# Layer-norm opening on eight Trainium2 cores: twelve tiles normalised on Pool, two column groups per tile for tiles 4 to 7, loads reordered

## Chip, cores and metric

The kernel runs on the 8 cores of one Trainium2 chip, one batch element on each, with no exchange between them. The time is device microseconds of the slowest core. Engines are named as in the profile: PE is TensorE, DVE VectorE, ACT ScalarE, POOL GpSimd (Pool), SP SyncE, which issues most DMAs.

## What is computed

The reference, cut to what matters here (eight batch elements of 4096 tokens by 1024):

```python
x = x + attn(layernorm(x))
x = x + ffn(layernorm(x))

def attn(x):
    normed = (x - mu) * rsqrt(var + LN_EPS) * ln_g + ln_b
    h = silu(normed @ W_hidden + b_hidden)
    v, gate = h[..., :2048], h[..., 2048:]
    qk = silu(normed @ W_qk + b_qk)
    q = qk * os_gamma[0] + os_beta[0]
    k = qk * os_gamma[1] + os_beta[1]
    sim = einsum('bid,biD->bdD', q, k) / seq_len
    out = v * sum(softmax(sim), axis=-1)[:, None, :] * gate
    return out @ W_out + b_out + x
```

The layer norm inside follows the outer one; the kernel folds both into one normalisation. ffn is two matrix products with ternary weights and a GELU between them. The change touches only the first stage: layer norm of x, and qk.

## The kernel before

The tokens are 32 tiles of 128 rows. Stage one computes qk, 4096 by 2048, and keeps it in SBUF. Later stages are the Gram matrix of qk with its softmax, the hidden and output projections, and the feed-forward pair.

In stage one the 2048 columns of W_qk are four **column groups** of 512. A group's weights arrive as four pieces p of two 128-row chunks each (`load_w`, 0.5 MB in f32, into ten staging slots) and are cast to bf16, even pieces on ScalarE, odd ones on Pool (`cast_w`; `wait_wcast` waits for them). A tile t is loaded (`load_xin`), VectorE takes its statistics (`stats`, lines 866 to 876), Pool raises the variance to the power -1/2 (`powers`, line 463), and VectorE normalises it to bf16 (`norm`, line 884) into one of two buffers `xn[t % 2]`. Tiles 0 to 7 are transposed on TensorE (`transposes`, eight 128 by 128 blocks, line 555) into PSUM, and evicted with scale and shift by ScalarE and VectorE (`evict_T`; tiles 0 to 3 half each, 4 and 5 on ScalarE, 6 and 7 on VectorE). From tile 8 on the normalised tile is stored to DRAM (`store_xn`), four tiles are read back with DMA transposes (`load_raw(G)`, G = t // 4), and VectorE scales and shifts them (`scale_shift(G)`, line 900). A tile's buffer in `xn` is free when its transposes or its store are done; tile 9 to 12 and later loads reuse three buffers `xin`, so each waits for the normalisation of the tile three back in that buffer.

`project(t, n, b, pieces)` (line 576) multiplies tile t with group n into PSUM bank b, eight matmuls of 512 columns (two a piece). The bank holds the bias first: from a one-row matmul (`bias`, line 559) in the opening, from ScalarE's copy (`preset`) later. ScalarE then applies SiLU (`silu`, line 756). The work is numbered in **units** of four products: units 0 to 7 are group 0 on tiles 0 to 3, group 0 on tiles 4 to 7, group 1 on tiles 0 to 3, and so on; from unit 8 on, unit u is tile u with all four groups. Banks 0 to 3 belong to even units and 4 to 7 to odd ones; a preset of unit u + 2 follows the SiLU of unit u. Pool adds qk over the tiles into column sums (`colsum`, `colsums_first` for tiles 0 to 7), four adds of 1.2 us a tile. These are wanted behind the first row of the Gram matrix (`gram`, line 624).

The order on each engine's queue is written out by hand, and each queue runs in order: an instruction that waits holds up all behind it. On Pool before:

```python
powers(0, 3)
cast_w(0, 1)
...
powers(10, 12)
colsums_first(0)
cast_w(3, 1)
cast_w(3, 3)
powers(12, 14)
colsums_first(1)
powers(14, 15)
colsums_first(2)
powers(15, 17)
```

## Time and profile before

| | us |
|---|---|
| median of 3 runs | 2086.91 (2085.35 to 2087.02) |
| the profiled execution | 2082.39 |
| its span, core 6 (slowest) | 2080.6 |
| spans of the other cores | 2069.4 to 2076.4 |
| PE busy | 2035.7 (98%) |
| DVE, ACT, POOL busy | 723.1, 678.1, 440.6 |

The span runs from the first to the last instruction of the slowest core; the execution's own time is 1.8 us longer. Times in the rows are microseconds from the span's start, durations in the views by line nanoseconds. A row of a timeline merges equal instructions in a row: start, length, engine, line, operation, destination and sources, count, and in brackets the idle time before it and who ended it. Some matmul records are missing, so counts of PE fall a few per cent short.

### The profile page before, as it was taken

To read this page: it belongs to the slowest core of one execution; us is meant where nothing else is said; L and a number is where in the kernel's file an instruction comes from. 1 tells how busy PE (TensorE), PEld (TensorE's weight loads), DVE (VectorE), ACT (ScalarE), POOL (GpSimd) and SP (SyncE) were. 2 spreads that over 40 slices of the span, in tenths; PEclk is the share of its full clock that TensorE was granted. 3 is DMA by queue.
4 is the path that set the end of the run, shared out by engine and by line. 5 is a ranking of instruction groups with operands and counts; after the bars stand their busy time and mean duration, and the time that the engine had idled before them with its cause. 6 is when DMAs were issued, how large, how long until landed. Compare 5 with 4: busy or idle time off the path is not lost.

```text
span 2080.6 us, 26284 instructions; the slowest of 8 cores (2069.4 to 2080.6 us)
## 1 busy us (share of the span) xinstructions
PE 2035.7 (98%) x9545; PEld 947.5 (46%) x9710; DVE 723.1 (35%) x885; ACT 678.1 (33%) x1021; POOL 440.6 (21%) x347
## 2 busy tenths in 40 slices
PE   5999999999999999999999999999999999999999
PEld 2444445556444444444444444444444444444444
DVE  5664223468656666566666400000000000000001
ACT  5766506774712213123132140303121221213030
POOL 1878800002351523514325110000000000000000
PEclk9999999999999999999999999999999999999999
DMA  9665125896945455445454591111120202020101
GB/s 302 188 206 168 48 84 168 222 247 91 209 146 162 154 175 187 152 157 185 166 190 118 191 298 62 41 51 51 41 61 32 71 21 81 13 89 1 61 1 41
DMA packets 141725, 256.66 MB, mean 123 GB/s; under 512 B 70048, under 2 KB 70176, under 8 KB 139424
## 3 DMA queue, kind: packets, MB, share of 16 engines
q1 hardware_dynamic: 134656, 242.39, 36.4%
q0 software_dynamic: 6944, 12.59, 4.1%
q8 instruction: 80, 1.31, 0.3%
q14 instruction: 45, 0.37, 0.1%
HBM read 179.44 MB, written 73.40 MB: 122 GB/s over the span
## 4 chain that ended last, share of the span: by engine, by line
PE 88%; DMA 6%; DVE 3%; issue 2%; POOL 0%; SPq 0%; ACT 0%; DVEq 0%; POOLq 0%; ACTq 0%
PE psum L728 21%; PE psum L712 21%; PE psum L679 13%; PE psum L624 11%; PE psum L576 10%; PE psum L697 10%; DMA qin<-w 3%; DMA wout<-wout 2%; DVE qout L1016 1%; DVE qout L1013 1%; PE psum L629 1%; DMA whid<-whid 1%; POOL wout L507 0%; DVE bst L869 0%; SPq L367 0%
## 5 line engine op out<-in xcount | busy, mean ns | idle before, releaser
L679 PE MATMUL psum<-nTr,whid 128*128 128x512 bf16 x2007 | 441.5, 379 | 4.2 <-ACT v L835 1.9
L728 PE MATMUL psum<-w2s,h 128*128 128x512 bf16 x2008 | 441.2, 379 | 2.1
L712 PE MATMUL psum<-yTr,w1s 128*128 128x512 bf16 x2006 | 441.1, 379 | 2.2
L854 ACT ACTIVATE h<-psum,pp_sb 128x512 bf16<-128x512 f32 x256 | 175.8, 687 | 650.6 <-PE psum L712 650.6
L1090 DVE TENSOR_TENSOR xr<-psum,xr 128x512 f32<-128x512 f32 x64 | 44.2, 691 | 833.4 <-PE psum L728 833.4
L679 PEld LDWEIGHTS psum<-nTr,whid 128*128 128x128 bf16 x2048 | 200.1, 98 | 243.7 <-issue 2.8
L728 PEld LDWEIGHTS psum<-w2s,h 128*128 128x128 bf16 x2048 | 200.4, 98 | 241.6
L712 PEld LDWEIGHTS psum<-yTr,w1s 128*128 128x128 bf16 x2048 | 200.4, 98 | 241.6
L624 PE MATMUL psum<-qk 128*128 128x512 bf16 (+3 forms) x1280 | 239.9, 349 | 0.9 <-DVE gsb L932 0.9
L697 PE MATMUL psum<-wout,A 128*128 128x512 bf16 x1003 | 225.1, 383 | 9.6 <-DVE A L1005 5.1
L576 PE MATMUL psum<-wqk_sb,nTw 128*128 128x512 bf16 x878 | 197.5, 384 | 2.9 <-DVE nTw L893 1.6
L835 ACT ACTIVATE v<-psum,pp_sb 128x512 bf16<-128x512 f32 x128 | 87.9, 686 | 332.3 <-PE psum L679 322.4
L1005 DVE SCALAR_TENSOR_TENSOR A<-v,s_sb,gate 128x512 bf16<-128x512 bf16 x128 | 146.4, 1145 | 111.9 <-ACT gate L835 111.5
L624 PEld LDWEIGHTS psum<-qk 128*128 128x128 bf16 x1280 | 120.4, 98 | 115.4 <-issue 3.9
L697 PEld LDWEIGHTS psum<-wout,A 128*128 128x128 bf16 x1024 | 100.9, 99 | 132.5 <-issue 14.7
L454 POOL TENSOR_TENSOR ssum<-qk,ssum 128x512 f32<-128x512 bf16 x120 | 142.1, 1211 | 8.3 <-ACT qk L756 4.9
L576 PEld LDWEIGHTS psum<-wqk_sb,nTw 128*128 128x128 bf16 x896 | 87.9, 99 | 108.8 <-issue 6.7
L835 ACT ACTIVATE gate<-psum,pp_sb 128x512 bf16<-128x512 f32 x128 | 87.9, 687 | 113.2 <-PE psum L679 113.1
L518 POOL TENSOR_TENSOR pw<-pw,nhalf 128x1 f32<-128x1 f32 x32 | 30.6, 956 | 389.7 <-DVE pw L1026 389.7
L756 ACT ACTIVATE qk<-psum 128x512 bf16<-128x512 f32 x128 | 76.0, 594 | 57.2 <-PE psum L576 55.7
L1016 DVE SCALAR_TENSOR_TENSOR qout<-qin,thr,qout 128x1024 bf16<-128x1024 f32 x64 | 82.2, 1285 | 7.0 <-DVE qout L1013 0.5
L514 POOL TENSOR_TENSOR xr<-xr,boutb 128x1024 f32<-128x1024 f32 x32 | 78.6, 2455 | 4.7
(83 smaller groups left out, 1027.7 us busy)
## 6 DMA issues: line engine op xcount, KB each, us to landing
wabs<-w SPq DMA_DIRECT2D x64, 512.0 KB, 6.0
qin<-w SPq DMA_DIRECT2D x64, 512.0 KB, 3.9
xr<-x SPq DMA_DIRECT2D x32, 512.0 KB, 6.4
x_h<-xr SPq DMA_DIRECT2D x32, 512.0 KB, 3.2
xr<-x_h SPq DMA_DIRECT2D x32, 512.0 KB, 3.3
out<-xr SPq DMA_DIRECT2D x31, 512.0 KB, 2.6
xin<-x SPq DMA_DIRECT2D x26, 512.0 KB, 4.9
wstage<-wqk SPq DMA_DIRECT2D x16, 512.0 KB, 19.3
```

The lines of the kernel that those rows point to most:

```text
L454: e.tensor_tensor(out=part, in0=qk[:, 4 * n:4 * n + 4, t, :], in1=part, op=ALU.add).then_inc(g_S, 1)
L514: e.tensor_tensor(out=xr[T % 6], in0=xr[T % 6], in1=boutb, op=ALU.add).then_inc(g_r1, 1)
L576: mm = e.matmul(bank(b), nTc(t // 4, c)[:, i * 128:(i + 1) * 128], wqk[:, n * 4096 + c * 512:n * 4096 + (c + 1) * 512], start=False, stop= ...
L624: mm = e.matmul(bank(4 * (r % 2) + b, lo * 128, 512 - lo * 128), qk[:, r, t, :], qk[:, 4 * b + lo:4 * b + 4, t, :], start=(t == 0), stop=( ...
L679: mm = e.matmul(bank(HBANK[ug % 5]), whid[u][:, c * 128:(c + 1) * 128], nTr[g % 2][:, c * 512:(c + 1) * 512], start=(c == 0), stop=(c == 7))
L697: mm = e.matmul(bank(4 + uo % 3), A[j][:, rows(i)], wout[j][:, n * 512:(n + 1) * 512], start=(j == 0), stop=(j == 15))
L712: mm = e.matmul(bank(uf % 4), w1s[j][:, c * 128:(c + 1) * 128], yTr[g % 2][:, c * 512:(c + 1) * 512], start=(c == 0), stop=(c == 7))
L728: mm = e.matmul(bank(4 + uo % 3), h1[j][:, rows(i)], w2s[j][:, n * 512:(n + 1) * 512], start=(j == 0), stop=(j == 31))
L835: e.activation(out=vgt[(ug // 2) % 2][hv], in_=bank(HBANK[ug % 5]), func=AF.Silu, bias=bhid[:, 16 * hv + jj:16 * hv + jj + 1]).then_inc(a_ ...
L854: e.activation(out=h1[j], in_=bank(uf % 4), func=AF.Gelu, bias=fb1[:, j:j + 1]).then_inc(a_g, 1)
L1005: e.scalar_tensor_tensor(out=A[jj], in0=vgt[i % 2][0], scalar=s_sb[:, jj:jj + 1], in1=vgt[i % 2][1], op0=ALU.mult, op1=ALU.mult).then_inc( ...
L1016: e.scalar_tensor_tensor(out=qout[k % 2], in0=qin[k % 2], scalar=hi, in1=qout[k % 2], op0=ALU.is_gt, op1=ALU.subtract).then_inc(v_q, 1)
```

## The change

- Pool normalises tiles 0 to 11 itself (`norms`, counted in `g_xn`), right behind the power of each; VectorE keeps the statistics and normalises from tile 12 on. `wait_xn` waits for the one or the other.
- Units 0 to 7 take a new order (`UNIT`): group 0 on tiles 0 to 3, group 1 on tiles 0 to 3, then tiles 4 to 7 with groups 0 and 1, each tile with both in turn (units 2 and 3 interleaved); then group 2 on 0 to 3 and 4 to 7, group 3 likewise. Tiles 4 to 7 are transposed into banks 0 to 3, and ScalarE evicts 4 and 6, VectorE 5 and 7.
- SP issues the loads in another order: two pieces of group 0 ahead of tile 2, group 1 around tile 4, tiles 5 to 11 ahead of groups 2 and 3.
- On VectorE the first statistics go ahead of the casts of the identity and the scale; `stats(4..7)`, the evictions of tiles 5 and 7, and `stats(8..12)` follow each other. On Pool the last two weight casts and the powers of tiles 12 and 13 go ahead of the first column sums.

```diff
+    def wait_xn(e, t):
+
+        if t < 12:
+            e.wait_ge(g_xn, t + 1)
+        else:
+            e.wait_ge(v_xn, t - 11)
+
+
+    UNIT = [(0, 0), (0, 1), (4, 0), (4, 1), (0, 2), (4, 2), (0, 3), (4, 3)]
+
+    def part(u, k):
+
+        return (UNIT[u][0] + k, UNIT[u][1]) if u < 8 else (u, k)
+
+    def nproj(t, n):
+
+        if t >= 8:
+            return 4 * t + n + 1
+        u, k = UNIT.index((t // 4 * 4, n)), t % 4
+        return 2 * k + u + 7 if u in (2, 3) else 4 * u + k + 1
+
+    def presets(u, k):
+
+        if u == 3:
+            return k + 1
+        return 2 * k + u + 1 if u in (4, 5) else 4 * u + k - 11
...
         load_xin(0)
         e.dma_start(out=identf, in_=iden_d).then_inc(ld_id, 16)
         e.dma_start(out=pp, in_=pp_d).then_inc(ld_pp, 16)
-        for t in range(1, 4):
+        load_xin(1)
+        load_w(0, (0, 1))
+        load_xin(2)
+        load_xin(3)
+        load_w(0, (2, 3))
+        load_w(1, (0, 1))
+        load_xin(4)
+        load_w(1, (2, 3))
+        for t in range(5, 12):
             load_xin(t)
-        load_w(0)
-        for t in range(4, 8):
-            load_xin(t)
-        for n in range(1, 4):
-            load_w(n)
-        for t in range(8, 12):
-            load_xin(t)
+        load_w(2, range(4))
+        load_w(3, range(4))
...
-        powers(0, 3)
+        def norms(first, last):
+            for t in range(first, last):
+                powers(t, t + 1)
+                e.wait_ge(g_pw, t + 1)
+                if 2 <= t < 10:
+                    e.wait_ge(p_tr, t - 1)
+                elif t >= 10:
+                    e.wait_ge(st_xn[t % 2], 16 * ((t - 8) // 2))
+                e.tensor_scalar(out=xn[t % 2], in0=xbuf(t), scalar1=mv[:, 2 * t:2 * t + 1],
+                                scalar2=pr[:, t:t + 1], op0=ALU.subtract, op1=ALU.mult).then_inc(g_xn, 1)
+
+        norms(0, 2)
         cast_w(0, 1)
-        powers(3, 4)
+        norms(2, 4)
         cast_w(0, 3)
-        powers(4, 8)
         cast_w(1, 1)
+        norms(4, 5)
         cast_w(1, 3)
-        powers(8, 10)
+        norms(5, 9)
         cast_w(2, 1)
+        norms(9, 10)
         cast_w(2, 3)
-        powers(10, 12)
-        colsums_first(0)
+        norms(10, 12)
         cast_w(3, 1)
         cast_w(3, 3)
         powers(12, 14)
+        colsums_first(0)
         colsums_first(1)
...
         def transposes(t):
-            e.wait_ge(v_xn, t + 1)
+            wait_xn(e, t)
             if t < 2:
                 e.wait_ge(a_bq, 2 * t + 2)
+            elif t < 4:
+                wait_nT(t - 2)
             else:
-
-                wait_nT(t - 2 if t < 4 else t // 2)
+                e.wait_ge(a_silu, t - 3)
             for c in range(8):
                 dst = bankT(4 + 2 * (t % 2) + c // 4)[:, (c % 4) * 128:(c % 4 + 1) * 128] if t < 4 else \
-                    bankT(t)[:, c * 128:(c + 1) * 128]
+                    bankT(t - 4)[:, c * 128:(c + 1) * 128]
                 mm = e.transpose(dst, xn[t % 2][:, c * 128:(c + 1) * 128], identb)
             mm.then_inc(p_tr, 1)
...
-            elif t < 6:
-                e.wait_ge(a_nT, 8 * t - 8)
             elif t < 8:
-                e.wait_ge(v_nT, 8 * t - 24)
+                e.wait_ge(v_nT if t % 2 else a_nT, 8 * (t // 2) + 8)
...
+        def first(p, i):
+            wait_nT(i)
+            wait_wcast(e, 0, p)
+            project(i, 0, i, [p])
+
+        transposes(0)
+        first(0, 0)
+        first(1, 0)
+        transposes(1)
+        first(0, 1)
+        first(1, 1)
+        transposes(2)
+        first(2, 0)
+        first(2, 1)
+        transposes(3)
+        for p in range(3):
+            first(p, 2)
+        for i in range(3):
+            first(3, i)
         for p in range(4):
-            wait_wcast(e, 0, p)
+            first(p, 3)
+        wait_nT(3)
+        for i in range(4):
+            bias(4 + i, 1)
+        for p in range(4):
+            wait_wcast(e, 1, p)
             for i in range(4):
-                if p == 0:
-                    if i == 2:
-                        transposes(3)
-                    wait_nT(i)
-                project(i, 0, i, [p])
-            if p > 0:
-                transposes(3 + p)
-        transposes(7)
+                project(i, 1, 4 + i, [p])
+            if p == 2:
+                transposes(4)
         for i in range(4):
             wait_nT(4 + i)
-            bias(4 + i)
-            project(4 + i, 0, 4 + i, range(4))
-        for u in range(2, 8):
-            n, h = u // 2, u % 2
+            bias(i, 0)
+            project(4 + i, 0, i, range(4))
+            if i == 0:
+                transposes(5)
+            e.wait_ge(a_pre, presets(3, i))
+            project(4 + i, 1, 4 + i, range(4))
+            if i == 0:
+                transposes(6)
+                transposes(7)
+        for u in range(4, 8):
+            n = UNIT[u][1]
             for p in range(4):
                 wait_wcast(e, n, p)
                 for i in range(4):
                     if p == 0:
-                        e.wait_ge(a_pre, 4 * u + i - 7)
-                    project(4 * h + i, n, 4 * h + i, [p])
+                        e.wait_ge(a_pre, presets(u, i))
+                    project(UNIT[u][0] + i, n, 4 * (u % 2) + i, [p])
...
         cast_w(0, 2)
         evict_T(2)
         evict_T(3)
-        evict_T(4)
-        evict_T(5)
         cast_w(1, 0)
         for k in range(4):
             silu(0, k)
-            e.wait_ge(a_silu, k + 1)
-            preset(2, k)
         cast_w(1, 2)
-        for u in range(1, NT):
+        evict_T(4)
+
+        def silu_and_preset(u, k, next_u):
+            silu(u, k)
+            e.wait_ge(a_silu, nproj(*part(u, k)))
+            preset(next_u, k)
+
+        for k in range(3):
+            silu_and_preset(1, k, 3)
+        evict_T(6)
+        silu_and_preset(1, 3, 3)
+        for k in range(4):
+            silu_and_preset(2, k, 4)
+            silu_and_preset(3, k, 5)
+            if k in (1, 2):
+                cast_w(2, 2 * k - 2)
+        for u in range(4, NT):
             if u == 16:
                 e.wait_ge(g_wqk, 8)
-                e.wait_ge(v_xn, 9)
+                e.wait_ge(g_xn, 9)
                 e.wait_ge(st_nT[2], 32)
             for k in range(4):
-                silu(u, k)
                 if u + 2 < NT:
-                    e.wait_ge(a_silu, 4 * u + k + 1)
-                    preset(u + 2, k)
-            if u in (1, 3):
-                cast_w(u // 2 + 2, 0)
-                cast_w(u // 2 + 2, 2)
+                    silu_and_preset(u, k, u + 2)
+                else:
+                    silu(u, k)
+            if u == 4:
+                cast_w(3, 0)
+                cast_w(3, 2)
...
         stats(0)
-        norm(0)
-        for t in range(1, 8):
+        e.wait_ge(ld_id, 16)
+        e.tensor_copy(identb, identf).then_inc(v_set, 1)
+        e.wait_ge(ld_pp, 16)
+        e.tensor_scalar(out=lngs, in0=lng, scalar1=(1.0 + EPS) ** -0.5, scalar2=None, op0=ALU.mult).then_inc(v_set, 1)
+        stats(1)
+        evict_T(0)
+        evict_T(1)
+        stats(2)
+        stats(3)
+        evict_T(2)
+        evict_T(3)
+        for t in range(4, 8):
             stats(t)
-            if t < 5:
-                evict_T(t - 1)
-            norm(t)
-        evict_T(6)
+        evict_T(5)
         evict_T(7)
-        stats(8)
-        for t in range(8, NT):
-            if t % 4 == 2 and t >= 14:
+        for t in range(8, 13):
+            stats(t)
+        for t in range(12, NT):
+            if t % 4 == 2:
                 scale_shift(t // 4 - 1)
             if t + 1 < NT:
                 stats(t + 1)

```

How this moves instructions. TensorE, from the first transposes on (L555 or L598 are transposes, L576 or L619 projections, L559 or L602 biases; xn_49 and xn_50 are the two buffers, nTw_51 tiles 0 to 3). Before:

```order
L555 MATMUL psum<-identb,xn_49 128x128 x8
L555 MATMUL psum<-identb,xn_50 128x128 x8
L555 MATMUL psum<-identb,xn_49 128x128 x8
L576 MATMUL psum<-wqk_sb,nTw_51 128x512 x4
L555 MATMUL psum<-identb,xn_50 128x128 x8
L576 MATMUL psum<-wqk_sb,nTw_51 128x512 x12
L555 MATMUL psum<-identb,xn_49 128x128 x8
```

Changed:

```order
L598 MATMUL psum<-identb,xn_49 128x128 x8
L619 MATMUL psum<-wqk_sb,nTw_51 128x512 x4
L598 MATMUL psum<-identb,xn_50 128x128 x8
L619 MATMUL psum<-wqk_sb,nTw_51 128x512 x4
L598 MATMUL psum<-identb,xn_49 128x128 x8
L619 MATMUL psum<-wqk_sb,nTw_51 128x512 x4
L598 MATMUL psum<-identb,xn_50 128x128 x8
L619 MATMUL psum<-wqk_sb,nTw_51 128x512 x20
```

Projections now stand between the transposes of tiles 0, 1, 2 and 3. Pool, from the cast of the last odd piece of group 1 to the first column sums (L463 or L493 are powers, L504 normalisations, L450 or L480 the first column sum of a group). Before:

```order
L440 CAST wqk_sb<-wstage_60 128x1024 [waits ld_wqk7]
L463 TENSOR_TENSOR pr<-mv,nhalf 128x1 [waits v_st] x2
L440 CAST wqk_sb<-wstage_62 128x1024 [waits ld_wqk9]
L440 CAST wqk_sb<-wstage_54 128x1024 [waits ld_wqk1]
L463 TENSOR_TENSOR pr<-mv,nhalf 128x1 [waits v_st] x2
L450 TENSOR_TENSOR ssum<-qk 128x512 [waits a_silu]
```

Changed, from the normalisation of tile 8 on:

```order
L504 TENSOR_SCALAR xn_49<-xstage_68,mv,pr 128x1024 [waits g_pw,p_tr]
L471 CAST wqk_sb<-wstage_62 128x1024 [waits ld_wqk9]
L493 TENSOR_TENSOR pr<-mv,nhalf 128x1 [waits v_st]
L504 TENSOR_SCALAR xn_50<-xin_46,mv,pr 128x1024 [waits g_pw,p_tr]
L471 CAST wqk_sb<-wstage_54 128x1024 [waits ld_wqk1]
L493 TENSOR_TENSOR pr<-mv,nhalf 128x1 [waits v_st]
L504 TENSOR_SCALAR xn_49<-xin_47,mv,pr 128x1024 [waits g_pw,st_xn0]
L493 TENSOR_TENSOR pr<-mv,nhalf 128x1 [waits v_st]
L504 TENSOR_SCALAR xn_50<-xin_48,mv,pr 128x1024 [waits g_pw,st_xn1]
L471 CAST wqk_sb<-wstage_56 128x1024 [waits ld_wqk3]
L471 CAST wqk_sb<-wstage_58 128x1024 [waits ld_wqk5]
L493 TENSOR_TENSOR pr<-mv,nhalf 128x1 [waits v_st] x2
```

Pool now waits for the stores of tiles 8 and 9 (`st_xn0`, `st_xn1`) and for the statistics of tile 13 ahead of its first column sum.

ScalarE, from the eviction of tile 6 to the last preset of unit 4 (L807 evicts, L824 is SiLU, L818 the preset behind it, L813 a cast). Changed:

```order
L807 ACTIVATE nTw_52<-psum,pp_sb,lngs 128x128 x8
L824 ACTIVATE qk<-psum 128x4x128
L818 ACTIVATE psum<-bqkb 128x512
...
L813 ACTIVATE wqk_sb<-wstage_61 128x1024
L824 ACTIVATE qk<-psum 128x4x128
L818 ACTIVATE psum<-bqkb 128x512
...
L813 ACTIVATE wqk_sb<-wstage_53 128x1024
L824 ACTIVATE qk<-psum 128x4x128
L818 ACTIVATE psum<-bqkb 128x512
```

Where lines are left out such pairs repeat: five pairs to the first cast, two to the second, and the pair behind it is the one that unit 4's last tile waits for. Before, the evictions of tiles 4 and 5 stood together ahead of all SiLUs.

## Rows read from the trace of the kernel before

**Rows 1.** The page, chain that ended last: share of the span by engine

```profile
PE 88%; DMA 6%; DVE 3%; issue 2%; POOL 0%; SPq 0%; ACT 0%; DVEq 0%; POOLq 0%; ACTq 0%
```

**Rows 2.** Timeline, core 6, TensorE (start us, us, engine, line, operation)

```profile
20.41 1.91 PE L576 MATMUL psum<-wqk_sb,nTw 128*128 128x512 bf16 x4
...
38.26 0.61 PE L555 MATMUL psum<-identb,xn 128*128 128x128 bf16 x8 [3.39 <-DVE nTw L893]
...
39.34 3.19 PE L576 MATMUL psum<-wqk_sb,nTw 128*128 128x512 bf16 x7 [0.16 <-issue]
...
47.20 43.34 PE L576 MATMUL psum<-wqk_sb,nTw 128*128 128x512 bf16 x196
...
90.38 4.91 PE L576 MATMUL psum<-wqk_sb,nTs 128*128 128x512 bf16 x22
```

**Rows 3.** Timeline, core 6, TensorE: tile 12, and the first gram row

```profile
118.00 32.32 PE L576 MATMUL psum<-wqk_sb,nTw 128*128 128x512 bf16 x146
...
256.14 19.16 PE L624 MATMUL psum<-qk 128*128 128x512 bf16 x88
```

**Rows 4.** Timelines of cores 5 and 4, TensorE, tile 12; waits of core 1

```profile
116.49 33.83 PE L576 MATMUL psum<-wqk_sb,nTw 128*128 128x512 bf16 x156
...
122.45 27.79 PE L576 MATMUL psum<-wqk_sb,nTw 128*128 128x512 bf16 x128
...
PE psum L576 <- DVE nTs L900: 3.3, 1, 3.3
```

**Rows 5.** Timeline, core 6, VectorE: evictions, statistics, normalisation, scaling

```profile
37.82 4.11 DVE L893 TENSOR_SCALAR nTw<-psum,lngs,pp_sb 128x128 bf16<-128x128 bf16 x16
...
49.73 1.29 DVE L869 BATCH_NORM_STATS2 bst<-xstage 128x6 f32<-128x512 f32 x2 [7.80 <-DMA xstage<-x]
...
92.64 0.81 DVE L884 TENSOR_SCALAR xn<-xin,mv,pr 128x1024 bf16<-128x1024 f32 x1
...
109.13 2.67 DVE L900 TENSOR_SCALAR nTw<-nTw,lngs,pp_sb 128x512 bf16<-128x512 bf16 x8 [4.56 <-DMA nTw<-xn_h]
...
132.83 5.25 DVE L900 TENSOR_SCALAR nTw<-nTw,lngs,pp_sb 128x512 bf16<-128x512 bf16 x8 [4.86 <-DMA nTw<-xn_h]
```

**Rows 6.** Stretches, core 6: busy of each engine, granted clock, DMA share, GB/s

```profile
40.00:44.00 4.00, 4.00 (x13) 1.22 (x12) 1.93 (x8) 3.73 (x7) 0.00 (x0) 0.66 1.00 349
```

**Rows 7.** Timeline, core 6, ScalarE: cast, evictions of tiles 4 and 5, SiLU, preset

```profile
14.69 1.06 ACT L745 ACTIVATE wqk_sb<-wstage 128x1024 bf16<-128x1024 f32 x1
...
30.59 5.68 ACT L739 ACTIVATE nTw<-psum,pp_sb,lngs 128x128 bf16<-128x128 bf16 x16 [4.63 <-PE psum L555]
...
38.33 0.58 ACT L756 ACTIVATE qk<-psum 128x512 bf16<-128x512 f32 x1
...
39.54 0.58 ACT L756 ACTIVATE qk<-psum 128x512 bf16<-128x512 f32 x1
```

**Rows 8.** Timeline, core 6, Pool; line 511: duration ns min/median/max

```profile
51.73 0.55 POOL L463 TENSOR_TENSOR pr<-mv,nhalf 128x1 f32<-128x1 f32 x1 [12.94 <-DVE mv L875]
...
59.58 1.69 POOL L450 TENSOR_TENSOR ssum<-qk 128x512 f32<-128x512 bf16 x1
...
91.83 0.55 POOL L463 TENSOR_TENSOR pr<-mv,nhalf 128x1 f32<-128x1 f32 x1
...
257.19 1.16 POOL L454 TENSOR_TENSOR ssum<-qk,ssum 128x512 f32<-128x512 bf16 x1 [0.57 <-ACT qk L756]
...
L511 POOL TENSOR_SCALAR xr<-xr,a,c x32: 1187/1631/1697, 563.8 to 1134.2; 128x1024 f32<-128x1024 f32 x32
```

**Rows 9.** Timeline, core 6, SP; DMA issues, us from issue to landing (last)

```profile
97.01 10.26 SPq L262 DMA_TRANSPOSE nTw<-xn_h  x8
...
nT_h<-nTw SPq DMA_DIRECT2D x2, 1024.0 KB, 15.9
...
xn_h<-xn SPq DMA_DIRECT2D x10, 256.0 KB, 3.6
...
xin<-x SPq DMA_DIRECT2D x15, 512.0 KB, 5.2
```

48 lines of the change are left out of this document (20 added, 28 removed).

## The prediction

> **What bounds the kernel.** I read the page's chain of waits first: 88% of it is matrix work on TensorE [rows 1], so a change in the opening is worth what it moves TensorE's start of dense work, and no more. Next the TensorE timeline of core 6, the slowest. Its first projections start at 20.41 us, with short runs and waits between; after the last transposes at 38.26 it multiplies almost without a break, the last tile of unit 1 starting at 47.20 (unit 1 is done at 48.9) [rows 2]. From tile 12 at 118.00 to the first gram matmul at 256.14 lie 640 matmuls, 0.2158 us each, 1.73 us for eight, with no wait [rows 3]. So what counts is when tile 8 (90.38) and tile 12 (118.00) start. The same stretch takes 138.1 us on all cores, but they enter it at different times: core 5 at 116.49, core 4 at 122.45, mean of eight 119.9; the late cores wait for tile 8, as core 1 does 3.3 us for VectorE's scaled tiles [rows 4]. I count a gain as 1 to 1 from there to the end: later stages start from TensorE events.
>
> The VectorE timeline shows why the opening is slow: statistics (1.29 us, then two small steps), normalisation (0.81 to 1.2) and evictions are one chain on it until 41.9, and then it waits 7.8 us, until 49.73, for tile 8, whose load stands behind twelve weight pieces [rows 5]. The DMA engines are full in this time (share 1.00, 349 GB/s from 40 to 44 us) [rows 6], so a load of 0.52 MB costs them about 1.5 us and order matters.
>
> **The change, part by part, on core 6.** Low clock: 0.43 us a matmul, as four of them show at 20.41; high: 0.216 [rows 2].
>
> Opening. Bias matmuls and tile 0's transposes move by 0.2 us at most (they waited for the identity, then for the bias copies). ScalarE's first weight cast, behind its eviction of tile 0, moves by the same and runs from 14.5 (before 14.69) to 15.5 [rows 7]; the second weight piece now lands ahead of tile 2 and Pool casts it by 14.5. So the first projections start at 15.6, not 20.4. But tile 1's transposes now stand behind them in TensorE's queue (17.4 to 18.4), tile 1 is evicted at 19.9, its four matmuls end at 21.8, and VectorE starts the statistics of tile 2 only at 19.6, after that eviction. Statistics take 2.0 us to Pool's power (49.73 to 51.73), the power 0.55 [rows 5, 8]; the normalisation on Pool is new. Nearest row: Pool's TENSOR_SCALAR over 128x1024 takes 1.19 us at least, 1.63 median, 1.70 at most [rows 8]. I take 1.25, near the minimum, since here it writes two bytes an element where that row writes four; bounds 1.19 and 1.70. A rule of the Trainium skill speaks against the move: "Trainium Architecture — The Big Picture" (the five engines, in one table) says that streaming elementwise work is twice as slow on GpSimd as on VectorE, which would be an estimated 1.6 us; by it the sum below would end 1.1 us later. The row's minimum speaks for less, its median agrees.
>
> So tile 2's transposes come at 23.5, tile 3's at 26.3, then 20 matmuls, some five at the low clock: unit 0 done at 32.2. Unit 1 (group 1 on tiles 0 to 3, whose pieces and casts are there by 34) takes four biases 0.9, 24 matmuls 5.2, tile 4's transposes 0.45 (to 38.8), eight more 1.7: done at 40.5 against 48.9 before. ScalarE's eviction of tile 4 takes 2.8 us for eight (half of 5.68 for 16) [rows 7], so TensorE waits from 40.5 to 41.9. Then tile 4 twice with the transposes of tile 5 between, and tiles 6 and 7 at 46.1 to 47.0.
>
> Here ScalarE sets the end. From 46.8 it has to evict tile 6 (2.7), then eight pairs of SiLU and preset at 1.21 each (38.33 to 39.54), and two casts of 1.0 [rows 7] before the preset that the fourth tile of unit 4 wants: 14.4 us, 61.2. TensorE is there at 59.9 and waits 1.3. Then 26 matmuls (5.6) and three units of 6.9: tile 8 starts at 87.6 (before 90.38), tile 12 could at 115.2 (before 118.0). That is **2.8 us** on core 6.
>
> Behind it: the third group (tiles 12 to 15). Tile 8's statistics now stand behind the evictions of tiles 5 and 7 on VectorE (2.06 each, by 16 in 4.11 [rows 5]), which wait for the transposes at 47.0: they start at 49.2, and Pool normalises tile 8 by 53.1. Then cast, tile 9, cast, power: 57.6. The normalisation of tile 10 wants tile 8's store landed (median 3.6 us from issue; I take 4.5, as the 1 MB store of the transposed tiles goes just ahead) [rows 9]: 57.8 to 59.1. Tile 13's load can only then be issued (59.7; 5 us to landing, rows 9) and its statistics reach Pool at 66.7. Pool's powers of tiles 12 and 13 now stand ahead of the first column sums, so these start at 67.2; before they started at 59.58. From there to the power of tile 15 Pool took 32.25 us (91.83) [rows 8], 3.1 of it two casts and two powers that now lie ahead: 29.2 remain, 96.4. Tile 15 is normalised at 97.2, not at 92.64. Before, 19.2 us went from there (store, SP's eight DMA transposes issued from 97.01, the scaling) to the end of the scaling at 111.8 [rows 5, 9]. So the group is ready at 116.4, against 115.2 when TensorE wants it: TensorE waits 1.2 and starts tile 12 at **116.5**, 1.5 us earlier than before. The SP queue: twelve weight pieces moved behind the x tiles cost nothing, group 2's first piece landing by about 40 and wanted at 61; tile 9 to 11 loads wait for normalisations that are long done.
>
> Later groups: scaling ends follow each other in about 26.3 us (111.8, 138.1), TensorE takes 27.6 a group, so no further wait. Pool's last column sum, at 257.19 before, ends under 264; it is wanted behind the 128 matmuls of the first gram row, 27.6 us after 254.6 [rows 8, 3].
>
> **Sum.** Core 6 gains 1.5 us, the mean of the eight cores 119.9 less 116.5, 3.4. The time is that of the slowest, and which it is is settled later. I take halfway: 2.4. Against the profiled execution that is 2082.4 to 2080.0; the median of the runs shown stands 4.5 above it, 2086.9, and with the same difference 2084.5. About 0.2% (4.2 us) is what a measurement of this kernel can tell from no change.
>
> **Rivals.** (a) **Pool is not late.** If the stores and tile 13's load land a microsecond each ahead of what I took (rows 9) and the column sums run at 1.16 us without VectorE beside them, the third group is ready by 115 and the opening sets tile 12 to 115.2: 2.8 us on core 6, 4.7 in the mean, 7.2 on core 4. Time 2082.2. For it: VectorE has less to do. Against it: the first column sums wait for tile 13 in any case. (b) **The clock falls in the wait at 40.5.** After the wait that ended at 38.26 the granted clock of 40 to 44 us was 0.66, between its levels 1.2 and 2.4 GHz, and seven matmuls took 3.19 us in place of 1.5 [rows 2, 6]; cores 1, 2 and 5 had the same wait and did not pay. Here it would push everything behind by 1.7: tile 12 at 118.2, even on core 6, 1.7 in the mean; 2086.1. (c) **The store of tile 8 lands late, and it is slower.** It stands in the queue right behind the transposed tiles' store; before, those took a median of 15.9 us to land, in a full queue [rows 9]. If tile 8's store lands with it (66), the normalisation of tile 10 moves by 8.2 us, and with it tile 13, the column sums, and the third group: tile 12 at 124.7, 6.7 later on core 6, 4.8 in the mean. Time 2092.7. It decides from 5.7 us of delay on. Against it: by count of bytes the weights have landed by 52, so the 1 MB should take about 3 us at the rate of rows 6. A slower Pool (1.70 a tile) adds 1.4 and only feeds (b) or (c).
>
> **Chances.** Forecast 0.50, (a) 0.22, (b) 0.15, (c) 0.13. Faster by over 0.2% means under 2082.7: most of (a), and a little of the forecast where the slowest core is one of the late ones, 0.24. Slower is (c), 0.13; within 0.2%, 0.63. The range leaves out most of (c) and the best end of (a): 2080.0 to 2089.0.
>
> **What would show it.** Right: first projection near 15.6; units 0 and 1 done near 40.5; a wait of about 1 us at 60 for ScalarE's presets; Pool's first column sum near 67; tile 8 at 87.6 and a short wait for VectorE's scaled tiles before tile 12 near 116.5 on all cores, which now stand closer together. Wrong: Pool's normalisation above 1.7 us, the first column sum before 63 or after 71, or a wait at tile 16 or later.

## The result, and the profile after

The change makes the kernel slower. The median of five runs is 2124.45 us (2100.67 to 2202.11), that of before, measured beside it, 2086.91 (2085.34 to 2087.45, five runs); the ratio is 1.0125, with a 95% interval of 1.0091 to 1.0159. It is taken over the three fastest of the five runs; in two of these some cores ran at a mean granted clock of 0.98, and the one without, 2100.67 us, is 0.7% above before. The median is outside the range of the prediction (2080.0 to 2089.0), and on the side to which it gave 0.13.

Two things lie in the 37.5 us. One is the change's own: in the profiled execution the spans of cores 0 to 3 are 2088.5 to 2099.2, all at a granted clock over 0.99, which is 19 us above the 2069.4 to 2080.6 of before at both ends; and the one run of the five in which all eight cores had 0.993 or 0.994 took 2100.67, 14 us above the median of before. The other is the clock: the profiled execution of the change has, on its cores 4 to 7, a stretch at a granted clock of 0.81, up to 160 us long, which costs a core up to 30 us, and core 5, the slowest, is one of them.

The page of the changed kernel, core 5 (its span, then the busy time by engine, the chain by engine and by line):

```profile
span 2122.9 us, 26476 instructions; the slowest of 8 cores (2088.5 to 2122.9 us)
...
PE 2071.6 (98%) x9714; PEld 954.3 (45%) x9714; DVE 706.2 (33%) x873; ACT 675.8 (32%) x1017; POOL 484.9 (23%) x359
...
PE 89%; DMA 5%; DVE 2%; POOL 2%; issue 1%; SPq 1%; ACT 0%; DVEq 0%; POOLq 0%; ACTq 0%
PE psum L796 21%; PE psum L780 21%; PE psum L747 15%; PE psum L692 11%; PE psum L765 10%; PE psum L619 9%; DMA wout<-wout 2%; DMA qin<-w 2%; POOL xn L504 1%; PE psum L697 1%; DVE qout L1096 0%; DMA whid<-whid 0%; SPq L290 0%; DVE qout L1093 0%; DVE nTs L972 0%
```

The chain is what it was [rows 1], 88 and now 89% of TensorE, but `POOL xn L504`, Pool's normalisation, now stands in it with 1% (0.9% where the chain is listed piece by piece, 19 us). The instructions by source line, that line on core 5 (durations in ns, least, median, most):

```profile
L504 POOL TENSOR_SCALAR xn<-xin,mv,pr x6: 3783/3784/3787, 8.3 to 77.2; 128x1024 bf16<-128x1024 f32 x6
L504 POOL TENSOR_SCALAR xn<-xstage,mv,pr x6: 3783/3784/3785, 28.2 to 61.6; 128x1024 bf16<-128x1024 f32 x6
```

That is the result in two rows. The prediction took 1.25 us, with 1.70 as the dearest [rows 8]; each of the twelve takes 3.78, within 4 ns. On VectorE the same pair of operations on the same shapes takes 0.81 at its least.

The timeline of TensorE of the changed kernel, core 5:

```profile
16.08 1.01 PE L619 MATMUL psum<-wqk_sb,nTw 128*128 128x512 bf16 x2 [2.69 <-ACT wqk_sb L813]
...
18.56 1.06 PE L598 MATMUL psum<-identb,xn 128*128 128x128 bf16 x8
21.59 1.87 PE L619 MATMUL psum<-wqk_sb,nTw 128*128 128x512 bf16 x4 [1.96 <-ACT nTw L807]
27.79 1.01 PE L598 MATMUL psum<-identb,xn 128*128 128x128 bf16 x8 [4.34 <-POOL xn L504]
...
32.31 0.61 PE L598 MATMUL psum<-identb,xn 128*128 128x128 bf16 x8 [1.80 <-POOL xn L504]
...
47.08 0.37 PE L602 MATMUL psum<-bqkb,onesb 1*128 1x512 bf16 x1 [1.42 <-ACT nTw L807]
...
55.60 1.01 PE L598 MATMUL psum<-identb,xn 128*128 128x128 bf16 x8 [3.69 <-ACT qk L824]
...
57.08 5.83 PE L619 MATMUL psum<-wqk_sb,nTw 128*128 128x512 bf16 x16
...
63.16 3.63 PE L619 MATMUL psum<-wqk_sb,nTw 128*128 128x512 bf16 x16
...
67.04 31.25 PE L619 MATMUL psum<-wqk_sb,nTw 128*128 128x512 bf16 x144
110.78 30.45 PE L619 MATMUL psum<-wqk_sb,nTs 128*128 128x512 bf16 x128 [12.49 <-DVE nTs L972]
141.06 4.26 PE L619 MATMUL psum<-wqk_sb,nTw 128*128 128x512 bf16 x19
```

The first projections come when they were forecast (16.08; 15.6 was said), well ahead of the 20.41 of [rows 2]. From tile 2 on, TensorE stands behind Pool: at 27.79, at 32.31, and at 55.60 for tile 7. That last wait is put down to a SiLU of ScalarE, but Pool's normalisation of tile 7 (next view) ends 0.25 us before it does (51.56 and 3.79 make 55.35). This wait of 3.69 us also costs clock: from 55 to 62 us the mean granted clock is 0.53, and the 16 matmuls of 57.08 take 5.83 us where the 16 of 63.16 take 3.63. All of cores 0 to 5 have such a fall at this wait. Then the long one: TensorE is through with all tiles that it has at 98.29, and waits 12.49 us for the scaled tiles 8 to 11. Before, this core started tile 8 at 88.86.

Who is late for tile 8 is in Pool's and VectorE's timelines, core 5 again:

```profile
51.56 3.79 POOL L504 TENSOR_SCALAR xn<-xstage,mv,pr 128x1024 bf16<-128x1024 f32 x1 [0.24 <-POOL pr L493]
60.82 0.56 POOL L493 TENSOR_TENSOR pr<-mv,nhalf 128x1 f32<-128x1 f32 x1 [5.47 <-DVE mv L950]
61.61 3.78 POOL L504 TENSOR_SCALAR xn<-xstage,mv,pr 128x1024 bf16<-128x1024 f32 x1 [0.24 <-POOL pr L493]
...
67.15 3.78 POOL L504 TENSOR_SCALAR xn<-xin,mv,pr 128x1024 bf16<-128x1024 f32 x1 [0.24 <-POOL pr L493]
...
72.69 3.79 POOL L504 TENSOR_SCALAR xn<-xin,mv,pr 128x1024 bf16<-128x1024 f32 x1 [0.24 <-POOL pr L493]
...
77.25 3.78 POOL L504 TENSOR_SCALAR xn<-xin,mv,pr 128x1024 bf16<-128x1024 f32 x1 [0.24 <-POOL pr L493]
80.98 2.02 POOL L471 CAST wqk_sb<-wstage 128x1024 bf16<-128x1024 f32 x2
...
85.05 1.15 POOL L480 TENSOR_TENSOR ssum<-qk 128x512 f32<-128x512 bf16 x1
```

```profile
56.79 2.11 DVE L965 TENSOR_SCALAR nTw<-psum,lngs,pp_sb 128x128 bf16<-128x128 bf16 x8 [4.77 <-PE psum L598]
58.82 1.27 DVE L944 BATCH_NORM_STATS2 bst<-xstage 128x6 f32<-128x512 f32 x2
...
102.24 8.28 DVE L972 TENSOR_SCALAR nTs<-nTs,lngs,pp_sb 128x512 bf16<-128x512 bf16 x8 [12.71 <-DMA nTs<-xn_h]
```

Read in order it is a loop through four engines. Tile 7 is normalised late (to 55.35), so transposed late, so evicted late by VectorE (56.79), and the statistics of tile 8 stand behind that eviction (58.82, where 49.2 was forecast). Then Pool takes four tiles at 3.78 each with powers and casts between them, until 81.03; the tiles are stored, eight DMA transposes are issued over 11.55 us from 84.77, and VectorE's eight scalings run from 102.24 to 110.5, each behind its transpose. From the last normalisation to TensorE's start lie 29.7 us of store, transposes and scaling. On the six cores 0 to 5 the wait before tile 8 is 8.7 to 13.3 us.

The windows of core 5 (us, busy time by engine with counts, granted clock, DMA share, GB/s) show what the wait costs besides itself, and where this core loses more:

```profile
98.00:111.00 13.00, 0.51 (x3) 0.14 (x2) 8.76 (x9) 3.73 (x7) 11.71 (x12) 0.67 0.46 124
111.00:121.00 10.00, 10.00 (x36) 3.93 (x35) 6.65 (x15) 4.00 (x7) 7.92 (x8) 0.74 0.89 265
121.00:131.00 10.00, 10.00 (x48) 4.58 (x47) 2.58 (x6) 6.83 (x13) 6.14 (x6) 1.00 0.54 107
...
1500.00:2010.00 510.00, 510.00 (x2365) 231.22 (x2363) 27.16 (x40) 95.49 (x139) 0.00 (x0) 1.00 0.15 48
2010.00:2123.00 113.00, 109.72 (x419) 45.24 (x416) 5.54 (x8) 14.43 (x21) 0.00 (x0) 0.81 0.05 19
```

After the wait the granted clock is 0.74 for ten microseconds, between its levels of 1.2 and 2.4 GHz: 36 matmuls in place of 48. Tiles 8 to 11 take 30.3 us from 110.78, not 27.6. And from 2010 to the end the clock is 0.81, which costs 0.19 of 113 us, 21 us; without it this core would have ended near 2101 (an estimate), close to the run of 2100.67.

So the sum on core 5, from the opening to the first Gram matmul (254.6 before, 279.2 now), is 9.4 us of later opening (98.29 less 88.86; 2.2 of it the slower matmuls of 57.08), 12.5 of wait and 2.7 of clock: 24.6. The mean over cores 0 to 5 is 277.0, against 257.7 for the eight cores before: 19 us.

### The profile page after: what moved, and what is told of

It is laid out like the page before. It is cut to its first block, busy times and chain, and to the rows that moved or that the text cites. A ratio compares the mean times of both kernels' runs of the same rounds, so it can differ in the third digit from the quotient of the medians.

```text
span 2122.9 us, 26476 instructions; the slowest of 8 cores (2088.5 to 2122.9 us)
## 1 busy us (share of the span) xinstructions
PE 2071.6 (98%) x9714; PEld 954.3 (45%) x9714; DVE 706.2 (33%) x873; ACT 675.8 (32%) x1017; POOL 484.9 (23%) x359
## 4 chain that ended last, share of the span: by engine, by line
PE 89%; DMA 5%; DVE 2%; POOL 2%; issue 1%; SPq 1%; ACT 0%; DVEq 0%; POOLq 0%; ACTq 0%
PE psum L796 21%; PE psum L780 21%; PE psum L747 15%; PE psum L692 11%; PE psum L765 10%; PE psum L619 9%; DMA wout<-wout 2%; DMA qin<-w 2%; POOL xn L504 1%; PE psum L697 1%; DVE qout L1096 0%; DMA whid<-whid 0%; SPq L290 0%; DVE qout L1093 0%; DVE nTs L972 0%
## 5 line engine op out<-in xcount | busy, mean ns | idle before, releaser
L796 PE MATMUL psum<-w2s,h 128*128 128x512 bf16 x2048 | 455.3, 386 | 0.0
L780 PE MATMUL psum<-yTr,w1s 128*128 128x512 bf16 x2048 | 450.8, 383 | 0.0
L619 PE MATMUL psum<-wqk_sb,nTw 128*128 128x512 bf16 x896 | 200.3, 385 | 5.3 <-ACT wqk_sb L813 2.7
L619 PEld LDWEIGHTS psum<-wqk_sb,nTw 128*128 128x128 bf16 x896 | 87.7, 99 | 113.4 <-issue 12.3
L824 ACT ACTIVATE qk<-psum 128x512 bf16<-128x512 f32 x128 | 76.0, 596 | 72.0 <-PE psum L619 71.8
```

What stands on the lines that cost most here:

```text
L619: mm = e.matmul(bank(b), nTc(t // 4, c)[:, i * 128:(i + 1) * 128], wqk[:, n * 4096 + c * 512:n * 4096 + (c + 1) * 512], start=False, stop= ...
L780: mm = e.matmul(bank(uf % 4), w1s[j][:, c * 128:(c + 1) * 128], yTr[g % 2][:, c * 512:(c + 1) * 512], start=(c == 0), stop=(c == 7))
L796: mm = e.matmul(bank(4 + uo % 3), h1[j][:, rows(i)], w2s[j][:, n * 512:(n + 1) * 512], start=(j == 0), stop=(j == 31))
```

## Experiments

### What the dear instruction is made of

**forms**: the kernel before, with twenty more TENSOR_SCALARs on Pool at its end: five pairs of operations, f32 and bf16 output, twice. The output of the kernel is unchanged; its time is not used.

```diff
+        for _ in range(2):
+            for out in (fo, fb):
+                for o0, o1 in ((ALU.subtract, ALU.mult), (ALU.mult, ALU.add), (ALU.mult, ALU.subtract),
+                               (ALU.add, ALU.mult), (ALU.mult, ALU.mult)):
+                    go(out=out, in0=f, scalar1=s1, scalar2=s2, op0=o0, op1=o1)
```

> The kernel before, with twenty Pool TENSOR_SCALARs over 128x1024 added behind the last output (their results go nowhere), so only their durations are read, not the time. Theory F1 (the operation pair decides): subtract then multiply takes about 3.8 us with 2-byte and with 4-byte output, multiply then add about 1.2 us with both. Theory F2 (the 2-byte output decides): every pair takes 3.8 us with 2-byte output and 1.2 us with 4-byte output.

Pool's timeline at the end, core 0, in the order of the loop (f_out is f32, f_outb bf16):

```profile
2071.76 3.79 POOL L553 TENSOR_SCALAR f_out<-f_in,mv,pr 128x1024 f32<-128x1024 f32 x1 [0.18 <-POOL f_in L556]
2075.72 1.19 POOL L553 TENSOR_SCALAR f_out<-f_in,mv,pr 128x1024 f32<-128x1024 f32 x1 [0.17 <-POOL f_out L553]
2077.08 3.79 POOL L553 TENSOR_SCALAR f_out<-f_in,mv,pr 128x1024 f32<-128x1024 f32 x1 [0.17 <-POOL f_out L553]
2081.04 1.20 POOL L553 TENSOR_SCALAR f_out<-f_in,mv,pr 128x1024 f32<-128x1024 f32 x1 [0.17 <-POOL f_out L553]
2082.41 1.20 POOL L553 TENSOR_SCALAR f_out<-f_in,mv,pr 128x1024 f32<-128x1024 f32 x1 [0.17 <-POOL f_out L553]
2083.78 3.79 POOL L553 TENSOR_SCALAR f_outb<-f_in,mv,pr 128x1024 bf16<-128x1024 f32 x1 [0.17 <-POOL f_out L553]
2087.74 1.20 POOL L553 TENSOR_SCALAR f_outb<-f_in,mv,pr 128x1024 bf16<-128x1024 f32 x1 [0.17 <-POOL f_outb L553]
```

A pair with a subtract in either place takes 3.79 us, the other three pairs 1.19 or 1.20, and bf16 output changes nothing; all twenty agree, in both turns of the loop. The row of [rows 8] on which the price was read is a (mult, add).

### Is it Pool's work, or the new order?

**vector_norm**: loads, units and TensorE's order as in the change, but VectorE normalises tiles 0 to 11 as before.

```diff
             for t in range(first, last):
                 powers(t, t + 1)
-                e.wait_ge(g_pw, t + 1)
...
-                e.tensor_scalar(out=xn[t % 2], in0=xbuf(t), scalar1=mv[:, 2 * t:2 * t + 1],
-                                scalar2=pr[:, t:t + 1], op0=ALU.subtract, op1=ALU.mult).then_inc(g_xn, 1)
```

> The change's loads, units and TensorE order, but VectorE normalises tiles 0 to 11 as before; only the powers stay on Pool. If Pool's normalisation was the whole loss and the new order is sound, the opening gains: tile 8 by 86 to 90, time 2081 to 2087. If the order of units and loads itself costs (tile 1's transposes behind projections, ScalarE's presets, tile 8 behind the evictions), the time stays over 2091 with VectorE normalising.

Median 2082.27 us, ratio to before 1.001 [0.9954, 1.0066]. First Gram matmul at 253.5 to 259.3, before 254.6 to 260.6. In the mean that is 255.6 against 257.7. The new order alone is not dear, and brings little; the interval of the time leaves room for 0.5% either way. VectorE's own queue is neither that of before nor that of the change here, for the normalisations stand between its evictions.

**after_again** is the change once more, beside the runs of vector_norm.

> The change unaltered, on the same chip as the other three. If the clock below full that its trace shows from 50 us on belongs to the change, granted clock is again under 0.995 on most cores and the time again 2100 or more; if it was a disturbance of one chip, the clock is 0.997 or more and the time about 2086.9 plus 17 to 20, the delay of tile 8 at full clock.

Median 2127.91, ratio 1.0207 [1.0082, 1.0332]. Here cores 0, 1, 4 and 5 have the stretch at 0.81 (mean clock 0.980 to 0.982, first Gram matmul at 300.4 to 304.2), and the other four not (271.3 to 275.3): in part other cores than in the first profile (4 to 7), so the stretch is not bound to certain cores.

**mult_add2**: the change, with Pool's normalisation written as x * p + (-mu * p). A small instruction (128x1, 0.26 us) forms -mu * p, in the memory of another constant that is free by then. (**mult_add**, the same with 48 bytes a partition of its own for it, overruns SBUF by 16 bytes and has no time.)

```diff
+                e.tensor_scalar(out=nb[:, t:t + 1], in0=mv[:, 2 * t:2 * t + 1], scalar1=pr[:, t:t + 1],
+                                scalar2=-1.0, op0=ALU.mult, op1=ALU.mult).then_inc(g_nb, 1)
+                e.wait_ge(g_nb, t + 1)
...
-                e.tensor_scalar(out=xn[t % 2], in0=xbuf(t), scalar1=mv[:, 2 * t:2 * t + 1],
-                                scalar2=pr[:, t:t + 1], op0=ALU.subtract, op1=ALU.mult).then_inc(g_xn, 1)
+                e.tensor_scalar(out=xn[t % 2], in0=xbuf(t), scalar1=pr[:, t:t + 1],
+                                scalar2=nb[:, t:t + 1], op0=ALU.mult, op1=ALU.add).then_inc(g_xn, 1)
```

> The change, but Pool's normalisation is written as x * p + (-mu * p), with one more Pool instruction of one column a tile. The forms run says that multiply then add takes 1.2 us where subtract then multiply takes 3.8. If that price is the whole loss, the normalisation takes 1.2 us, TensorE starts tile 8 near 88 and tile 12 near 117 with full clock (0.997 or more), and the time is within 0.3% of the kernel before. If the order of the queues also loses (tile 8's statistics behind two evictions, the column sums behind the powers of tile 13), tile 12 starts after 119 and the time is over 0.3% above before.

Ratio 0.9995 [0.9978, 1.0013]: one instruction's pair of operations takes back the whole loss (first Gram matmul 258.6 in the mean, before 257.7). This run is also the test of the rest of the prediction, since here Pool's price is nearly the one it took. The line on core 6, and TensorE's timeline there:

```profile
L509 POOL TENSOR_SCALAR xn<-xin,pr,gam x6: 1194/1195/1196, 8.5 to 62.9; 128x1024 bf16<-128x1024 f32 x6
```

```profile
15.85 1.87 PE L624 MATMUL psum<-wqk_sb,nTw 128*128 128x512 bf16 x4 [2.69 <-ACT wqk_sb L818]
17.51 1.06 PE L603 MATMUL psum<-identb,xn 128*128 128x128 bf16 x8
...
24.57 1.01 PE L603 MATMUL psum<-identb,xn 128*128 128x128 bf16 x8 [2.17 <-POOL xn L509]
...
32.59 1.03 PE L607 MATMUL psum<-bqkb,onesb 1*128 1x512 bf16 x4
...
42.50 0.37 PE L607 MATMUL psum<-bqkb,onesb 1*128 1x512 bf16 x1 [1.42 <-ACT nTw L812]
...
62.00 26.49 PE L624 MATMUL psum<-wqk_sb,nTw 128*128 128x512 bf16 x122 [1.30 <-ACT psum L823]
89.87 27.79 PE L624 MATMUL psum<-wqk_sb,nTs 128*128 128x512 bf16 x128 [1.38 <-ACT psum L823]
117.86 7.50 PE L624 MATMUL psum<-wqk_sb,nTw 128*128 128x512 bf16 x34 [0.21 <-DVE nTw L977]
```

The row of 89.87 names a preset of ScalarE, and is misleading. Tile 8 needs the presets of unit 8, which ScalarE ends at 85.3; what ends just ahead of the start is VectorE's scaling of tiles 8 to 11, at 89.62 (the same quarter of a microsecond lies between 110.52 and 110.78 in the change):

```profile
82.14 7.48 DVE L977 TENSOR_SCALAR nTs<-nTs,lngs,pp_sb 128x512 bf16<-128x512 bf16 x8 [8.48 <-DMA nTs<-xn_h]
```

**before_pool**: the kernel before, with its own loads, units and order, and Pool normalising tiles 0 to 11 by (subtract, mult). **pool_again** is the same once more, later.

```diff
-        powers(0, 3)
+        norms(0, 2)
         cast_w(0, 1)
-        powers(3, 4)
+        norms(2, 4)
...
         def norm(t):
+            if t < 12:
+                return
             e.wait_ge(g_pw, t + 1)
```

> The kernel before with one part of the change alone: Pool normalises tiles 0 to 11 in the subtract form (3.8 us each), loads, units and TensorE order as before. If Pool's normalisation is the cause, this is as slow as the change or slower: the first stage ends 20 us or more later, time 2105 to 2130. If the new order is needed for the loss, it stays under 2095.

> before_pool once more (the order of before, the subtract pair on twelve tiles): its clock was whole and its ratio 1.005. If the subtract pair alone brings the stretches, they should show here in some run; if it takes the order of the change as well, the clock stays whole and the ratio is 1.005 again.

Ratios 1.005 [1.0033, 1.0067] and 1.0028 [1.0018, 1.0039]. Tile 8 starts at 98.9 to 106.0 and the first Gram matmul comes at 264.7 to 273.4. The means of the first Gram matmul are 268.9 and 268.2, so the dear pair costs the old order 11 us by this measure (6 to 10 by the ratios), and the new one 19. before_pool was expected at 2105 to 2130 if Pool is the cause and under 2095 if the loss needs the new order; its median of 2095.08, and 2091.05 in pool_again, say that both have a share. In the new order the statistics of tile 8 stand behind the eviction of tile 7, and so behind Pool's normalisation of it; that this is the difference was not tried by itself.

### Where in the chain the microseconds count

**slow_first8** and **slow_last4**: mult_add2, with the dear pair on tiles 0 to 7 or on tiles 8 to 11 (`t >= 8` in the line below).

```diff
+                if t < 8:
+                    e.tensor_scalar(out=xn[t % 2], in0=xbuf(t), scalar1=mv[:, 2 * t:2 * t + 1],
+                                    scalar2=pr[:, t:t + 1], op0=ALU.subtract, op1=ALU.mult).then_inc(g_xn, 1)
+                else:
```

> mult_add2 with the dear subtract form (3.8 us) on tiles 0 to 7 alone. By durations: Pool's first eight normalisations hold up the transposes of tiles 2 and 3 and of tiles 6 and 7; TensorE is some 8 to 10 us late at tile 8, with no long wait right before it. Time 2092 to 2100 if the granted clock stays whole. If the stretches of granted clock 0.81 come from the slow opening, they show here too, and the time passes 2110.

> mult_add2 with the dear form on tiles 8 to 11 alone. Four times 2.6 us more in the chain from tile 8's statistics to the DMA transposes: TensorE's opening is as in mult_add2, and it waits 6 to 10 us before tile 8, in dense work. Time 2092 to 2098 if the clock stays whole. If a long wait in dense work brings the 0.81 stretches, they show here, on a pair of cores or more, and the time passes 2110.

slow_first8: 1.0184 [1.0145, 1.0223]; slow_last4: 1.0059 [1.0021, 1.0096]. Both ratios hold runs with cores at 0.98, so the traces are read instead. In the profile of slow_first8 four cores (0, 1, 4, 5) had the stretch at 0.81; on the other four tile 8 starts at 101.9 to 103.6, and the first Gram matmul comes at 267.9 to 271.0, 11 us later than before, with hardly a wait before tile 8 (at most 2.4): the loss lies in the opening itself. With slow_last4 the opening is as in mult_add2 and TensorE waits 9.1 to 13.6 us before tile 8, with the first Gram matmul at 266.2 to 270.5 on the cores with a whole clock. Against mult_add2, whose eight cores have their first Gram matmul at 258.6 in the mean, each half alone costs some 10 us, and both together 18 (277.0): they nearly add.

**before_stall** and **before_stall2** take Pool out of it: the kernel before, with 12 or 24 memsets on VectorE (128x1024, 1.26 us apart, of a buffer that nobody reads) ahead of its scaling of tiles 8 to 11.

```diff
+            if t == 14:
+                for i in range(12):
+                    e.memset(xstage[5], 0.0).then_inc(v_dum, 1)
+                    e.wait_ge(v_dum, i + 1)
```

> The kernel before with twelve memsets of 128x1024 on VectorE ahead of the scaling of tiles 8 to 11, so that TensorE waits some 11 us before tile 8, in the middle of dense work, and nothing else changes. If such a wait of all cores is what brings the lower granted clock afterwards, the clock of the stretch behind it falls under 0.95 on most cores and the time rises by more than the wait, 15 us or more. If the wait alone costs, the time rises by 9 to 12 us and the clock stays at 0.995 or more.

> The kernel before with 24 VectorE memsets (1.26 us apart) ahead of the scaling of tiles 8 to 11; twelve of them hid half behind the DMA transposes and left a wait of 2.5 to 7 us. Here TensorE waits 14 to 20 us before tile 8. If a long wait in dense work is enough for a granted clock of 0.81 behind it, it shows on some cores and the time is over 2120; if the wait alone costs, all cores are 15 us late at most and the time is 2095 to 2104 with clock 0.995 or more.

Twelve gave waits of 2.5 to 7.2 us before tile 8, half of what was expected, since the rest hid beside the DMA transposes for which VectorE waits anyway; the first Gram matmul is 4.6 us late in the mean, and the ratio, 0.9999 [0.9969, 1.0029], cannot resolve that: the run decides nothing. Twenty-four gave waits of 17.0 to 19.8 us on all cores, the first Gram matmul at 275.3 to 277.3, and 1.0093 [1.0062, 1.0125]. A pure wait before tile 8, without any Pool instruction, thus costs the end of the kernel what it moves the Gram matrix: 18.6 us in the mean there, 0.9% of the time. Nothing behind gives it back.

### Does the pair bring the stretches at 0.81?

The traces of the change, after_again, slow_first8 and slow_last4 show the stretch, and all four have both the new order and the subtract. **triple_first8** has the timing of slow_first8 without a subtract: mult_add2 with the normalisation of tiles 0 to 7 done three times over.

```diff
+                for i in range(2 if t < 8 else 0):
+                    e.tensor_scalar(out=xn[t % 2], in0=xbuf(t), scalar1=pr[:, t:t + 1],
+                                    scalar2=nb[:, t:t + 1], op0=ALU.mult, op1=ALU.add).then_inc(g_dup, 1)
+                    e.wait_ge(g_dup, 2 * t + i + 1)
```

> mult_add2, with the cheap form run three times on each of tiles 0 to 7 (3 x 1.2 us and two waits of 0.17, 3.9 us), so that TensorE's schedule is that of slow_first8 with no subtract anywhere. If the late opening alone brings the stretches of granted clock 0.81, they show here on some cores and the time is 2115 or more; if the subtract form itself brings them, the clock stays whole and the time is 2092 to 2102. Either way tile 8 starts near 102 on cores with a whole clock.

Four runs of 2090.11 to 2094.96, 1.0061 [1.0044, 1.0078], every clock at 0.995 or more, first Gram matmul at 268.1 to 272.2. That left the subtract under suspicion. Four more runs were made on one chip. **first8_again** is slow_first8 unchanged; **mult_sub_first8** has (mult, subtract) on tiles 0 to 7; **triple_all12** triples the cheap pair on all twelve tiles (`range(2)` in the diff above), so that it has the timing of the change and no subtract.

> slow_first8 once more, on this chip beside the others. If the subtract pair brings the 0.81 stretches: two to four cores at 0.81 again, ratio 1.015 or more. If they came by chance there: clocks whole and 1.006.

> The run slow_first8 with the other dear pair, (mult, subtract), on tiles 0 to 7: the same result up to rounding, 3.79 us by the run forms. If any subtract pair brings the 0.81 stretches, two to four cores show them and the time is 25 to 40 us over before, as slow_first8 (1.018); if the order of the pair matters or they came by chance, all clocks stay over 0.99 and the time is 12 us over before, as triple_first8 (1.006).

> The changed kernel with all twelve tiles normalised on Pool by the cheap pair (mult, add), three times in a row, so 3.6 us and small waits a tile where the subtract pair takes 3.78. Theory A (the late opening costs what it moves the dense part, and the 0.81 stretches come with the subtract pair): waits of 8 to 13 us before tile 8 as in the change, first Gram matmul at 273 to 279 on all eight cores, granted clock over 0.99 on all of them, time over before by 15 to 20 us, ratio 1.007 to 1.010. Theory B (the 0.81 stretches come with the late opening): two to four cores at 0.81 for some 160 us, the time 30 to 45 us over before.

first8_again: 1.0054 [1.0038, 1.007], every clock over 0.99 in all four runs. The same kernel had 1.0184 on another chip, so the pair is not enough to bring the stretches. Nor is it needed: the kernel before has runs of 2107.89, 2108.45 and 2112.34 us with two cores at 0.98 (no trace was kept of these; 160 us at 0.81 would give that mean and those 30 us). mult_sub_first8: 1.0058 [1.0039, 1.0077], as triple_first8, one of its ten runs (2111.11) with cores at 0.983 and 0.984. triple_all12: 2108.10, 1.0108 [1.0093, 1.0124], four runs within 2107.11 to 2109.14, every clock at 0.992 or more, and the first Gram matmul at 279.3 to 284.7. TensorE's timeline of triple_all12, core 1:

```profile
60.69 1.01 PE L608 MATMUL psum<-identb,xn 128*128 128x128 bf16 x8 [4.50 <-POOL xn L514]
...
71.53 31.25 PE L629 MATMUL psum<-wqk_sb,nTw 128*128 128x512 bf16 x144
114.62 30.47 PE L629 MATMUL psum<-wqk_sb,nTs 128*128 128x512 bf16 x128 [11.84 <-DVE nTs L982]
```

This is the change's timeline (110.78 there) some 4 us later, for three cheap instructions with their waits take 3.9 us and 0.5 goes to -mu * p: 4.4 us a tile in place of 3.8. A Pool that takes that long per tile, without any subtract, moves the first Gram matmul by 24 us in the mean (281.9) and costs 1.1%. The change moves it by 19 us; before_stall2, with 18.6, cost 0.9%, so about 0.9% is the change's own share (an estimate), and the rest of its 1.0125 comes from the cores at 0.98.

### A version a little faster than before

Two things that mult_add2's profile still showed: the statistics of tiles 8 and 9 stand behind the evictions of tiles 5 and 7, and the first column sums behind the powers of tiles 12 and 13 (they start at 70.65 on core 6, and TensorE waits up to 4.2 us for tile 12). **mult_add_early** and **early_again**, the same once more, move both.

```diff
-        powers(12, 14)
         colsums_first(0)
+        powers(12, 14)
...
-        for t in range(4, 8):
+        for t in range(4, 10):
             stats(t)
         evict_T(5)
         evict_T(7)
-        for t in range(8, 13):
+        for t in range(10, 13):
             stats(t)
```

> As mult_add2, and two orders put right by the theory that Pool's queue sets tile 12: VectorE takes the statistics of tiles 8 and 9 ahead of the evictions of tiles 5 and 7, and Pool's first column sums go ahead of the powers of tiles 12 and 13, as before. Theory: the third group is ready 4 to 8 us sooner than in mult_add2, TensorE does not wait at tile 8 or 12, tile 12 starts near 115, and the time is 3 us or more under before. Rival: ScalarE's presets and the start of the dense work set it, then it is within 1 us of mult_add2.

> mult_add_early once more, in more rounds: if it beats the kernel before for a reason, the ratio is again near 0.9976 and its interval ends below 1; if the first result was chance, the interval holds 1.

0.9976 [0.9964, 0.9987], and 0.9984 [0.9971, 0.9997] (2077.36 against 2079.18): 2 to 5 us faster than before, and the waits at tile 12 are gone but for one of 1.0 us. The waits at tile 8, expected to go too, stay on most cores, up to 4.2 us. Which of the two moves brings the gain was not tried, and the interval of mult_add_early still touches that of mult_add2.

## Why the prediction was wrong

The step that failed is the price of one instruction: "Nearest row: Pool's TENSOR_SCALAR over 128x1024 takes 1.19 us at least", from which 1.25 was taken, with 1.70 as the upper bound. It measured 3.78. The row had the right engine, instruction and shape, and the wrong pair of operations, and the bounds were those of that row's own spread, not of what was unknown. The one row with the right pair was VectorE's, [rows 5], and a ratio between the engines for that pair was not to be had from the trace. The reason given for a price near the minimum, two bytes written in place of four, is refuted too: forms shows no difference.

A second step is missing from the sum. "Then 26 matmuls (5.6) and three units of 6.9: tile 8 starts at 87.6" follows TensorE's work alone; the chain that makes tiles 8 to 11 ready (Pool, store, DMA transposes, VectorE's scaling) is worked out only for the third group, tiles 12 to 15, and for tile 8 its wait was put at nothing. In the change this is the wait of 8.7 to 13.3 us, and even with the cheap pair (mult_add2) seven of eight cores wait 1.3 to 3.1 us there. A small slip besides: the starts of tile 12 before have a mean of 119.6, not 119.9, which takes 0.3 us off the mean gain and changes no conclusion.

The rule of the Trainium skill that was weighed there ("Trainium Architecture — The Big Picture", the five engines in one table: twice as slow on GpSimd as on VectorE) gave an estimated 1.6 us. Against VectorE's 0.81, the measured 1.19 is 1.5 times and the 3.78 of the subtract 4.7 times, so the trace is near the rule for the cheap pair and far from it for the one used; here the measurement decides.

Taken point by point, with the change on core 5 and then mult_add2 on core 6, where that price was 1.20 and 0.5 for the small instruction:

- First projection at 15.6: 16.08 and 15.85. Transposes of tile 1 from 17.4: 18.56 and 17.51. These hold, since TensorE's own projections still end after Pool has normalised tile 1 (12.84 and 3.78 make 16.6).
- Transposes of tile 2 at 23.5: 27.79, and 24.57. The first place where the price shows; 4.3 us late.
- Unit 0 done at 32.2: 37.2, and 32.6. Wait from 40.5 to 41.9 for ScalarE's eviction of tile 4: 45.7 to 47.1, and 41.1 to 42.5. The wait was forecast as 1.4 and is 1.42 in both.
- ScalarE's presets hold TensorE 1.3 us near 60: absent in the change, where Pool had made TensorE later than ScalarE, and 1.30 us at 60.7 in mult_add2.
- Statistics of tile 8 at 49.2, normalised by 53.1: 58.82 and 65.39 in the change; in mult_add2 49.98 and 54.4.
- First column sum at 67.2: 85.05, and 70.65; it was to be called wrong after 71.
- Tile 8 at 87.6, against 90.38 before: 110.78, and 89.87. In mult_add2 the wait of 1.38 for VectorE's scaled tiles takes back most of what was left of the gain; the prediction had none here.
- Third group ready at 116.4, tile 12 at 116.5: 141.06, and 117.86. The mechanism, Pool's column sums ahead of the power of tile 15, is there in mult_add2 as waits of 0.2 to 4.2 us at tile 12 on seven cores. The cores do not stand closer together for it (117.1 to 123.4, before 116.5 to 122.5), and two of them wait 0.9 us at tile 16, which the prediction had named as a sign of being wrong.

So where Pool's price is nearly the one that was taken, the kernel is mult_add2 and shows no measurable difference, which is where the forecast put its 0.63; tile 8 and tile 12 come 2.3 and 1.4 us later on core 6 than was said. None of the rivals named the main thing that happened. A slower Pool was dismissed in a sentence ("adds 1.4") since it was counted from 1.25 to 1.70; at 3.78 the same chain gives 2.5 us a tile, of which some ten reach the end through the opening and some ten through tiles 8 to 11, as slow_first8 and slow_last4 show apart. Rival (b), the clock falling in a wait, did not happen at the wait it was meant for (45.7), but it did at the next, for tile 7 (2.2 us on core 5), and at the long one (2.7 us). Rival (c) needed tile 12 to be 6.7 us late by a store; here tile 8 was 20 us late and no store was late for it: between Pool's tiles 9 and 10 lie only a cast and a power (70.93 to 72.69). Of its own signs of being wrong the prediction had named the one that came, a normalisation above 1.7 us.

One part of the median is outside any sum: of the 37.5 us, the 18 to 24 beyond the change's own 14 to 19 go with the stretches at 0.81. What starts them stays open, and so does whether a late opening makes them more frequent. Four of the change's first five runs had cores below 0.99, and all four of after_again and of slow_first8, but none of triple_first8, first8_again and triple_all12. The chips differ as much, though: the kernel before, run beside them, had such cores in 7 of 13 runs beside after_again and 4 of 13 beside slow_first8, against 1 of 17 and 1 of 18 on the two chips of the last three.

## What to carry to other kernels

The price of an elementwise instruction is read from a row with the same engine, shape and pair of operations; where the trace has no such row, the bound must reach well beyond the spread of the nearest one, because here a subtract in place of an add tripled it. Before a subtract goes to Pool, write it as a mult and an add with a negated scalar: one instruction more on a 128x1 tile, 0.26 us and 0.5 with its waits, saved 2.6 us on each 128x1024. And when work moves to an engine that feeds a loop (normalise, transpose, evict, statistics of the next tile), its price counts once a turn; ask what total makes the next group late, not only what the single step adds, and follow that chain for every group, the first one too.

## What the runs showed of the hardware

- On Pool, TENSOR_SCALAR over 128x1024 f32 takes 3.78 to 3.79 us with a subtract as first or second operation, and 1.19 to 1.20 with (mult, add), (add, mult) or (mult, mult), for f32 and bf16 output alike (forms). Both scalars were read from 128x1 tiles; constants in their place, and other instructions with a subtract, were not tried. VectorE takes 0.81 at its least for (subtract, mult).
- A wait of TensorE can be paid for twice. After waits of 8.7 to 13.3 us before tile 8 (cores 0 to 5 of the change) the four tiles behind took 29.0 to 30.5 us in place of 27.6; on core 5 the granted clock of the first ten was 0.74. After 17 to 20 us (before_stall2) they took 29.4 to 30.2, hardly more. Short waits do it at times: after 3.1 to 3.3 us, three cores of the kernel before took 29.0 to 29.2; after 3.0 to 3.1, three cores of mult_add2 took 27.6 to 27.8 us of work, as with no wait.
- The stretch at a granted clock of 0.81 is not one of the short falls behind a wait: TensorE works all through it. In the four profiles that have it, it is about 160 us long (159.8 to 162; 97 and 113 where the kernel ended first), comes to cores 0 and 1, 4 and 5 or 6 and 7 together, within 0.3 us of each other, and begins at 39, 70, 106, 112, 118 or 2010 us. The windows of the changed kernel, core 6:

```profile
20.00:40.00 20.00, 12.43 (x47) 5.21 (x48) 11.01 (x32) 8.09 (x18) 14.05 (x8) 0.99 0.98 319
...
60.00:100.00 40.00, 40.00 (x153) 16.18 (x151) 14.37 (x35) 25.94 (x43) 34.32 (x24) 0.81 0.49 117
...
150.00:200.00 50.00, 50.00 (x192) 20.67 (x190) 23.59 (x48) 28.74 (x48) 36.19 (x34) 0.81 0.69 179
200.00:250.00 50.00, 50.00 (x233) 22.72 (x232) 14.66 (x28) 34.44 (x59) 40.96 (x38) 1.00 0.61 125
```

Eight more matmuls in ten microseconds, 0.21 in place of 0.26 us each, once it is over. On this core TensorE was so late by it that the wait before tile 8 was 2.7 us only; slowed work filled the hole, and the first Gram matmul came at 292.0, 13 to 17 us behind cores 0 to 5.
